# Three in-place VectorE copies between the loads and the spreads of fp8 weight slabs

## What was changed

After each load from DRAM, DVE copies the fp8 slab onto itself as 32-bit words, and the spread to bf16 waits for that copy also. The loads' own waits stay as they are. The copies have 512 words per partition for gate and up, 1536 for down.

```diff
                     cum8 = c["gq8"]
-                    w = {"gq8": cum8}
+                    c = sch.emit("v", lambda v: v.tensor_copy(
+                        g8[:, :].bitcast(mybir.dt.uint32),
+                        g8[:, :].bitcast(mybir.dt.uint32)),
+                        waits={"gq8": cum8}, inc="s_v")
+                    q_g = c["s_v"]
+                    w = {"gq8": cum8, "s_v": q_g}
...
                     cumu8 = c["gu8"]
-                    w = {"gu8": cumu8}
+                    c = sch.emit("v", lambda v: v.tensor_copy(
+                        u8[:, :].bitcast(mybir.dt.uint32),
+                        u8[:, :].bitcast(mybir.dt.uint32)),
+                        waits={"gu8": cumu8}, inc="s_v")
+                    q_u = c["s_v"]
+                    w = {"gu8": cumu8, "s_v": q_u}
...
                     cum8 = c["gd8"]
-                    w = {"gd8": cum8}
+                    c = sch.emit("v", lambda v: v.tensor_copy(
+                        d8[:, :].bitcast(mybir.dt.uint32),
+                        d8[:, :].bitcast(mybir.dt.uint32)),
+                        waits={"gd8": cum8}, inc="s_v")
+                    q_d = c["s_v"]
+                    w = {"gd8": cum8, "s_v": q_d}
```

## What the kernel has to compute

```python
def _quantized_matmul(x, w, scale):
    wq = w.astype(jnp.float8_e4m3fn).astype(x.dtype)
    y = jnp.einsum('bsi,io->bso', x, wq)
    return y * scale
gate = jax.nn.silu(_quantized_matmul(x, gate_w, gate_scale))   # H 2048 -> I 6144
up = _quantized_matmul(x, up_w, up_scale)
fuse = gate * up
return _quantized_matmul(fuse, down_w, down_scale)             # I 6144 -> H 2048
```

## Where the time went without the edit

| | |
|---|---|
| two timed executions | 5356.77 us, 5692.73 us |
| profiled execution, device time | 5226.65 us |
| its span | 5224.8 us |
| cores in it | 5194.0 to 5224.8 us, granted clock 0.860 to 0.875 |
| PE busy | 3637.8 us (70%) |
| DVE busy | 1520.3 us (29%) |
| POOL busy | 669.4 us (13%) |
| gate and up stage, first half | about 1303 to 2072 us, PE busy 676.31, DVE 94.85, DMA share 0.87, clock 0.99 |
| gate and up stage, second half | about 3858 to 4645 us, PE busy 674.48, DVE 118.25, DMA share 0.85, clock 0.97 |

### One profiled run, no edit

One profiled execution on the slowest core, in us unless ns is written; L12 is line 12 of the kernel. 1 busy time (PEld: TensorE's weight loads), 2 busy tenths in 40 slices (PEclk: granted clock), 3 DMA queues, 4 the chain that ended last, 5 costly groups with the idle time before them and its releaser, 6 DMA issues. The chain is left out here.

```text
span 5224.8 us, 42334 instructions; the slowest of 8 cores (5194.0 to 5224.8 us)
## 1 busy us (share of the span) xinstructions
PE 3637.8 (70%) x15680; PEld 1566.4 (30%) x16000; DVE 1520.3 (29%) x1488; ACT 768.9 (15%) x700; POOL 669.4 (13%) x713
## 2 busy tenths in 40 slices
PE   2586775872989887888026776858629999978870
PEld 0232332330433333333002332323203333333430
DVE  1466673016111111000424676620251111100004
ACT  1134332001000000000012333310110000000010
POOL 1111110000222221110011111101002222211100
PEclk6798887985999999999557888979859999989995
DMA  4664553644888888974236655545448888879833
GB/s 58 65 61 45 57 49 33 62 50 89 102 100 101 102 98 96 110 95 62 89 61 62 61 48 50 49 40 57 60 87 103 103 99 103 103 91 109 95 56 89
DMA packets 1058154, 398.31 MB, mean 76 GB/s; under 512 B 1000528, under 2 KB 1000576, under 8 KB 1053856
## 3 DMA queue, kind: packets, MB, share of 16 engines
q0 software_dynamic: 1039520, 353.64, 61.2%
q1 hardware_dynamic: 18432, 41.95, 2.5%
HBM read 572.74 MB, written 25.17 MB: 114 GB/s over the span
## 5 line engine op out<-in xcount | busy, mean ns | idle before, releaser
L365 PE MATMUL pp<-ln2b,gb 128*128 128x512 bf16 x3008 | 678.4, 380 | 198.8 <-DMA gb<-g 195.3
L365 PE MATMUL pp<-ln2b,ub 128*128 128x512 bf16 x3012 | 676.2, 379 | 82.8 <-DMA ub<-u 79.8
L921 PE MATMUL pp<-fuse,db 128*128 128x512 bf16 x3040 | 684.6, 386 | 54.6 <-DMA db<-d 51.3
L365 PE MATMUL pp<-ln,inslab 128*128 128x512 bf16 x2004 | 487.3, 401 | 285.7 <-DMA inslab<-win 166.3
L597 PE MATMUL pp<-comb,ost 128*128 128x512 bf16 x2006 | 464.9, 391 | 86.0 <-DMA ost<-wout 83.3
L106 DVE TENSOR_SCALAR utmp<-pp,usc_s 128x1024 bf16<-128x1024 f32 x96 | 123.2, 1284 | 1329.8 <-PE pp L365 1242.9
L365 PEld LDWEIGHTS pp<-ln2b,gb 128*128 128x128 bf16 x3072 | 294.5, 98 | 583.6 <-issue 245.4
L365 PE MATMUL pp<-ln,gslab 128*128 128x512 bf16 x2010 | 450.5, 379 | 2.0
L365 PEld LDWEIGHTS pp<-ln2b,ub 128*128 128x128 bf16 x3072 | 294.4, 98 | 463.9 <-issue 123.8
L921 PEld LDWEIGHTS pp<-fuse,db 128*128 128x128 bf16 x3072 | 304.7, 99 | 427.6 <-issue 76.1
L365 PEld LDWEIGHTS pp<-ln,inslab 128*128 128x128 bf16 x2048 | 208.0, 102 | 563.6 <-issue 347.7
(11 more groups left out here) (94 smaller groups left out, 2360.5 us busy)
## 6 DMA issues: line engine op xcount, KB each, us to landing
gb<-g POOLq DMA_DIRECT2D x96, 512.0 KB, 2.9
ub<-u POOLq DMA_DIRECT2D x96, 512.0 KB, 2.9
db<-d POOLq DMA_DIRECT2D x32, 1536.0 KB, 5.3
inslab<-win POOLq DMA_DIRECT2D x64, 512.0 KB, 6.8
gslab<-wgt POOLq DMA_DIRECT2D x64, 512.0 KB, 6.6
ost<-wout POOLq DMA_DIRECT2D x32, 1024.0 KB, 9.7
g<-wg POOLq DMA_DIRECT2D x96, 256.0 KB, 6.5
u<-wu POOLq DMA_DIRECT2D x96, 256.0 KB, 6.6
```

The costliest lines, as they stand in the source:

```text
L365: last = t.matmul(pp[pair][:, sub * 512:(sub + 1) * 512], slab[:, slot * nk * 128 + k * 128: slot * nk * 128 + (k + 1) * 128], mov[:, k * ...
L921: last = t.matmul(pp[d % 2][:, sub * 512:(sub + 1) * 512], db16[:, sl * FI + k * 128: sl * FI + (k + 1) * 128], fuse[:, k * TH + sub * 512 ...
```

## On the chip

The kernel now needs 13.3% more time.

The changed kernel is slower: the ratio of its time to that of the kernel before is 1.1326, with a 95% interval of 1.1264 to 1.1388. Its profiled execution took 5907.23 us against 5226.65 us before. Executions in which one die (cores 0 to 3 or 4 to 7) ran at a lower granted clock are left out of the ratios and times here, for every kernel, and where only such an execution was profiled its other die is read; with them the median of all 11 executions after is 6188.07 us.

What follows compares the result with a forecast made beforehand. Gate and up stage held by POOL's serial chain of loads and spreads. 6.5 us more per block times 94 is 610 us, plus 10 us in the down stage: 620 us on 5227 to 5357, said as 5940 us, range 5780 to 6170.

Steps and rivals of the forecast that it cites:

- The mechanism: Gate and up stage: gate copy queues on DVE behind this block's up eviction and product; TensorE idles 6.2 us per block.
- The gap: Gate and up stage: from the last up matmul's end, product 2.3 us, gate matmuls begin at 6.2 us.
- The copy and its signal: Gate and up stage: DVE's gate copy with its signal, after the product, takes 0.8 us.
- The gate group after idleness: Gate and up stage: gate matmuls after idleness take 9.38 instead of 7.07 us, half of it at the low clock.
- The sum: Whole kernel: 610 us in the gate and up stage and 10 us in the down stage, 620 us added.
- the base: Whole kernel: time before the change, 5227 to 5357 us, to which 620 us is added.
- The forecast block: Gate and up stage: up group ends at about 22.6 us against 16.1 before, 6.5 us more per block, times 94.
- The down stage: Down stage: DVE is free, so its 1.8 us copy follows the load directly; 10 us for both halves.
- The two conditions for ending not slower: Gate and up stage: slab copied while TensorE works, shorter DMA queue gives back 0.6 us; near 5360 us, same 4%.

## Review

### Why the prediction was right

The forecast was slower by about 620 us, with 5940 us as the likeliest time and 5780 to 6170 as the range; the executions compared here took 5900 to 5953 us.

**The mechanism held.** The main cause of the outcome is that DVE (VectorE) works in order. The gate copy of the next block was appended behind this block's up eviction and product, which need the block's last matmul. A slab that lay in SBUF long before could no longer be spread while TensorE worked, so TensorE stood idle for the rest of the product, the copy and the spread: 6.58 us in the block looked at. Three runs show it. With no copy anywhere, and only the gate spread made to wait for the product of the block before, the kernel took 1.123 times the time before (the change: 1.1326). With the gate copy alone left out and the other two kept, it took 1.0091 times that. With all copies kept and only the order changed, so that a block's copies stand ahead of the evictions of the block before it, the kernel took 5304.51 us in one execution against 5200 to 5214. The Trainium skill, "PSUM — Partial Sum Buffer", section "Engine vs sequencer instructions", calls the queue of VectorE strict FIFO; the trace agrees, since the copy started 0.10 us after the product's end, although its load had been issued 12 us before and a load landed after 6.5 us (median).

**The gap was sized nearly right.** Forecast from the end of the last up matmul: product ended at 2.3 us, gate matmuls begin at 6.2. Measured in one block: 2.28 and 6.58; over all blocks but the first of each half the gap was 6.6 us. The copy and its signal were put at 0.8 us and took 1.14 (1710.63 to 1711.77), though the copy alone was shorter than thought, 0.43 us instead of 0.6. The rest is the hand-over: POOL issued the spread 0.61 us after the copy ended.

**The gate group after idleness was sized right, but its price is not its length.** Forecast 9.38 us; the mean over the 96 groups is 886.8 / 96 = 9.24 us, against 7.07 us at full clock. Its weight loads follow each other in 0.43 us at first. The Trainium skill, "TensorE: Matmul & The Clock Gate", section "Wait — 56ns, not 53.3ns?", gives 426.7 ns from one cold matmul of 512 columns to the next; the rows agree, 0.15 us of load and 0.28 us of idleness. With 28 extra matmuls ahead of each gate group to keep TensorE busy, that group ran at 380 ns per matmul again. Yet only 65 us of the 204 us of matmul time were gained, because the up slab then became the wait, 128.9 us of it. The forecast's own times held this: the up slab could feed TensorE at 15.0 us and the gate group ended at 15.6, so the low clock was to cost 0.6 us a block, an estimate of 58 us over 96 blocks.

**The sum was too small by a tenth, and the base too high by about as much.** The forecast block was 22.6 us against 16.1, so 6.5 more. Measured from one gate group to the next, the mean was 22.8 us against 15.5, so 7.3 more, and the forecast 610 us in this stage were some 690. Two terms were mis-sized. The larger is the block before: 16.1 us was twice one half block of 8.04 us, but the other half of the same block took 8.41, and the mean block only 15.5. A block held 1.4 us of waiting (63.6 us for gate spreads without the first of each half, and 67.8 us for up spreads, over 96 blocks), not the 2.0 us that 16.1 holds beside two groups of 7.07. The smaller is the hand-over from DVE to POOL, 0.3 us too small, of which the shorter gate group took a part back. The forecast then put its 620 us on a base of about 5320, from the times 5227 and 5357; the times compared here were 5200 to 5230 before. That 5940 came out so near to 5907 is luck: the base was some 100 us too high and the sum some 70 us too small.

**The down stage cost nothing.** Forecast 10 us; TensorE's waits there went from 47.4 to 51.3 us. The copy took 0.96 us (forecast 1.8). In the block below it ended 5.3 us before the spread was due, because the spread waits there for TensorE to free its slot:

```profile
5579.32 0.96 DVE L106 COPY d<-d 128x1536 uint32<-128x1536 uint32 x1 [23.11 <-DMA d<-wd]
...
5585.55 0.54 POOL L926 DMA_DIRECT2D db<-d  x1 [17.81 <-PE pp L936]
```

**The two conditions for ending not slower were not met.** They were a copy made while TensorE works, and 0.6 us given back by lighter DMA traffic. The order on DVE ruled out the first: once the order was changed, the kernel came to within 80 to 100 us of the time before, 0.9 us per block for two copies. The second did not come about: a load of a gate or up slab landed after 6.4 to 6.6 us (median) before, after and with the order changed, though the DMA share in the stretch from 1400 to 2000 us fell from 0.88 to 0.60 with the change. A copy that DVE was free for was cheap for another reason: from a load's landing to the issue of its spread 0.61 us passed without a copy and 1.19 us with one, so it added 0.58 us.

### What to carry to other kernels

Before an operation goes into an in-order queue, read what stands ahead of it there and when that ends. A copy of 0.43 us cost nearly 7 us a block because it stood behind work that needs the current block's last matmul; the same copy ahead of that work cost about half a microsecond. Take the time of a block from many blocks: one half block of 8.04 us stood here for a mean of 7.8. When an idle gap also lowers the granted clock, don't add the slower matmuls to the gap at full price: look first at whether they hide the next wait.

### What the runs showed of the hardware

- A gap of 6.6 us (median) before each gate group brought the granted clock to 0.83 in the stretch from 1400 to 2000 us, from 1.00 before; with the gap filled by matmuls it read 0.99. The windows of that stretch (busy of PE, PEld, DVE, ACT, POOL, then clock, DMA share, GB/s), after:

```profile
1400.00:2000.00 600.00, 427.94 (x1699) 177.16 (x1698) 73.99 (x105) 30.13 (x27) 90.00 (x106) 0.83 0.60 70
```

  and with the gap filled:

```profile
1400.00:2000.00 600.00, 542.38 (x2445) 236.82 (x2443) 76.00 (x107) 28.97 (x26) 90.01 (x106) 0.99 0.60 70
```

  In the changed kernel each of the 96 gate groups opened with 6 to 14 matmuls (of 32) of over 0.5 us, most of them 631 ns, and went on at 379 ns: the low level of the clock (1.2 GHz), then the high one (2.4 GHz). In the kernel before only the first group of each half did.
- The copies took 427 ns for 512 words and 961 ns for 1536, so 0.52 ns per further word. The Trainium skill, "VectorE: DVE Perf Modes", section "The perf-mode tier table (the rule you actually need)", gives 1227 ns for an fp32 copy of 2048 elements; carrying the slope of these uint32 copies on gives an estimate of 1228 ns, so the rows agree.
- An engine step put between a load and the DMA that waits for it cost little more than its own work where the engine was free. In the changed kernel the up copy started 0.14 us after its load landed, took 0.43 us, and POOL issued the spread 0.62 us after the copy ended (medians); without a copy POOL issued it 0.61 us after the landing. The loads themselves landed no sooner. Median us from issue to landing (last number), core 1 before:

```profile
g<-wg POOLq DMA_DIRECT2D x96, 256.0 KB, 6.6
u<-wu POOLq DMA_DIRECT2D x96, 256.0 KB, 6.4
```

  and after:

```profile
g<-wg POOLq DMA_DIRECT2D x96, 256.0 KB, 6.5
u<-wu POOLq DMA_DIRECT2D x96, 256.0 KB, 6.5
```
